# Splitting x unscaled for a two-part graph-attention product, with its factor moved into the weights

### What is the reference?

```python
Wh = x @ W.T
s_i = Wh @ r[:256, 0]
s_j = Wh @ r[256:, 0]
e = s_i[:, None] + s_j[None, :]
e = jnp.where(e >= 0, e, 0.2 * e)
e = jnp.where(adj == 0, -jnp.inf, e)
out = jax.nn.softmax(e, axis=1) @ Wh
out = jax.nn.gelu(out, approximate=False)
y = x + out
mean = jnp.mean(y, axis=-1, keepdims=True)
var = jnp.var(y, axis=-1, keepdims=True)
return (y - mean) / jnp.sqrt(var + 1e-5)
```

### What does the change do?

x is rounded to float32r as it is, without V; the border column for the denominators is one. ScalarE writes the negated high part of x, and a DMA issued by GpSimd adds x to it, which leaves the low part. V goes into the weights instead: ScalarE scales while it rounds, and VectorE multiplies by V and subtracts the high part in one operation per tile. The high-by-low matmul takes 256 columns instead of 258. The product with W is made in three float32r matmuls for six of the eight row tiles, from parts of W and of the transposed sums. The first adjacency tiles are laid out in the order in which they are loaded, the first gate comes between the factors X and V, and four idle matmuls stand in place of two after the row factors are spread.

```diff
-        self.nc.scalar.copy(self.m.hT[:, v % self.SLOTS, :], self.transposed(v)).then_inc(self.hTc, 1)
+        hT = self.m.hT_hi if v in self.by_parts else self.m.hT
+        self.nc.scalar.copy(hT[:, v % self.SLOTS, :], self.transposed(v)).then_inc(self.hTc, 1)
+
+    def act_round_w(self, act):
+        self.nc.scalar.copy(self.m.wT_hi[:], self.m.wT_in[:]).then_inc(self.w_hi, 1)
+
+    def dve_low_w(self, dve):
+        dve.wait_ge(self.w_hi, 1)
+        self.nc.vector.tensor_tensor(self.m.wT_lo[:], self.m.wT_in[:], self.m.wT_hi[:].bitcast(F32),
+                                     ALU.subtract).then_inc(self.w_lo, 1)
+
+    def dve_low_transposed(self, dve, v):
+        dve.wait_ge(self.hTc, v + 1)
+        if v >= self.SLOTS:
+            dve.wait_ge(self.wh, v - self.SLOTS + 1)
+        self.nc.vector.tensor_tensor(self.m.hT_lo[:, v % self.SLOTS, :], self.transposed(v),
+                                     self.m.hT_hi[:, v % self.SLOTS, :].bitcast(F32),
+                                     ALU.subtract).then_inc(self.hT_lo, 1)
 
     def act_gelu(self, act, v):
...
+    def pe_product_by_parts(self, pe, v):
+
+        pe.wait_ge(self.hT_lo, v + 1)
+        pe.wait_ge(self.w_lo, 1)
+        for b in range(self.c.FB):
+            high = self.m.hT_hi[:, v % self.SLOTS, bass.ts(b, P)]
+            low = self.m.hT_lo[:, v % self.SLOTS, bass.ts(b, P)]
+            self.nc.tensor.matmul(self.product(v), high, self.m.wT_hi[:, b, :], start=(b == 0), stop=False)
+            self.nc.tensor.matmul(self.product(v), high, self.m.wT_lo[:, b, :], start=False, stop=False)
+            last = self.nc.tensor.matmul(self.product(v), low, self.m.wT_hi[:, b, :], start=False,
+                                         stop=(b == self.c.FB - 1))
+        last.then_inc(self.wh, 1)
+
...
             def load_x(g):
                 if g - OWN >= XR:
-                    sp.wait_ge(Vx_ready, GT * (g - XR + 1))
+                    wait_for_low_x(sp, g - XR)
+                    sp.wait_ge(s_ready, GT * (g - XR + 1))
                 at = (g - OWN) % XR
...
+            for g in range(1, NG):
+                pool.wait_ge(x_neg_ready, g)
+                pool.dma_start(x_lo[:, g % WR, split(g), :], x_split(g), accum_op=ALU.add).then_inc(
+                    x_lo_added[g % WR], 16)
...
             def factors(g):
 
                 act.wait_ge(s_ready, GT * g + GT)
-                if g == VR:
-                    act.wait_ge(multiplied, FULL)
-                elif g > VR:
-                    act.wait_ge(Vx_lo_ready, g - VR)
                 v = slice(GT * g, GT * g + GT)
                 nc.scalar.activation(X[:, v], m.S[:, v], ACT.Exp, bias=shift[:], scale=1.0 - ALPHA).then_inc(X_ready, 1)
-                nc.scalar.activation(Vx[:, g % VR, :, c.F], m.S[:, v], ACT.Exp, scale=ALPHA).then_inc(V_ready, 1)
+                if g == 0:
+                    gate(0)
+                if GT * g < PLAIN_TILES:
+                    v = slice(GT * g, min(GT * g + GT, PLAIN_TILES))
+                    nc.scalar.activation(Vx[:, v, c.F], m.S[:, v], ACT.Exp, scale=ALPHA).then_inc(Vx_V_ready, 1)
+                if GT * g + GT > PLAIN_TILES:
+                    v = slice(max(GT * g, PLAIN_TILES), GT * g + GT)
+                    nc.scalar.activation(V[:, v], m.S[:, v], ACT.Exp, scale=ALPHA).then_inc(V_ready, 1)
 
             def scale_x(k):
                 g, t = k // GT, k % GT
-                act.wait_ge(V_ready, g + 1)
-                nc.scalar.activation(Vx[:, g % VR, t, 0:c.F], x_tile(g, t), ACT.Copy,
-                                     scale=Vx[:, g % VR, t, c.F:c.F + 1]).then_inc(Vx_ready, 1)
+                act.wait_ge(Vx_V_ready, g + 1)
+                nc.scalar.activation(Vx[:, k, 0:c.F], x_tile(g, t), ACT.Copy,
+                                     scale=Vx[:, k, c.F:c.F + 1]).then_inc(Vx_ready, 1)
 
             def high_x(g):
-                act.wait_ge(Vx_ready, GT * g + GT)
-                if g == 1:
-                    act.wait_ge(consts, 2)
+                wait_for_x(act, g)
                 if g > WR:
                     act.wait_ge(multiplied, c.last_step_of(g - WR) + 1)
-                nc.scalar.copy(Vx_hi[:, g % WR], Vx[:, g % VR]).then_inc(Vx_hi_ready, 1)
-
-            def scaled_group(g):
-                factors(g)
-                for t in range(GT):
-                    scale_x(GT * g + t)
-                high_x(g)
+                nc.scalar.copy(x_hi[:, g % WR, split(g), 0:c.F], x_split(g)).then_inc(x_hi_ready, 1)
+
+            def negated_x(g):
+                act.wait_ge(x_hi_ready, g)
+                nc.scalar.mul(x_lo[:, g % WR, split(g), :], x_hi_read[:, g % WR, split(g), 0:c.F],
+                              -1.0).then_inc(x_neg_ready, 1)
 
             def high_weights(i):
-                act.wait_ge(weighted, c.weighings(i))
-                if i >= FULL + PH:
-                    act.wait_ge(multiplied, i - PH + 1)
-                nc.scalar.copy(P_hi[:, i % PH, filled(i)], weights_at(i)).then_inc(hi_ready, 1)
+                for t, tile in enumerate(tiles_of(i)):
+                    act.wait_ge(weighted, c.weighings(i - 1) + t + 1)
+                    act.wait_ge(V_ready, STEPS[i][0] // GT)
+                    if i >= PLAIN + PH:
+                        act.wait_ge(multiplied, i - PH + 1)
+                    nc.scalar.activation(P_hi[:, i % PH, tile], weights_at(i)[:, tile], ACT.Copy,
+                                         scale=V[:, STEPS[i][0] + t:STEPS[i][0] + t + 1]).then_inc(hi_ready, 1)
...
             gate(3)
             scale_x(3)
+            high_x(1)
             row_factors(1)
+            negated_x(1)
             for i in range(GT, FULL):
                 gate(i)
             row_half(1)
-            scaled_group(1)
+            factors(1)
             gate(FULL)
             gate(FULL + 1)
-            gate(FULL + 2)
-            for i in range(FULL, NS):
+            for i in range(PLAIN, NS):
                 k = STEPS[i][0]
                 g = k // GT
                 high_weights(i)
-                if k == GT:
-                    gate(FULL + 3)
-                elif k == GT + 1:
-                    factors(2)
-                    scale_x(2 * GT)
-                elif k == GT + 2:
-                    gate(TWO)
-                    scale_x(2 * GT + 1)
-                elif k == GT + 3:
-                    scale_x(2 * GT + 2)
-                    scale_x(2 * GT + 3)
-                    high_x(2)
-                    gate(TWO + 1)
+                if i < TWO:
+                    gate(i + 2)
+                    if i == FULL + 1:
+                        high_x(2)
+                        factors(2)
+                    if i == FULL + 2:
+                        negated_x(2)
                 else:
                     for load in range(gates_due(i - 1), gates_due(i)):
                         gate(load)
-                    if k % GT == 0 and g < NG - 2:
+                    if k % GT == 0 and g < NG - 2 or i == NS - 4:
                         factors(g + 1)
-                        scale_x(GT * g + GT)
-                        scale_x(GT * g + GT + 1)
-                    elif k % GT == 2:
-                        scale_x(GT * g + GT + 2)
-                        scale_x(GT * g + GT + 3)
                         high_x(g + 1)
-                    elif g == NG - 2 and i < NS - 2:
-                        scaled_group(g + 1)
+                        negated_x(g + 1)
...
             def low_weights(i):
-                dve.wait_ge(hi_ready, i - FULL + 1)
-                if i >= FULL + PH:
+                if i >= PLAIN + PH:
                     dve.wait_ge(multiplied, i - PH + 1)
-                nc.vector.tensor_tensor(P_lo[:, i % PH, filled(i)], weights_at(i), P_hi_read[:, i % PH, filled(i)],
-                                        ALU.subtract).then_inc(lo_ready, 1)
-
-            def low_x(g):
-                dve.wait_ge(Vx_hi_ready, g)
-                nc.vector.tensor_tensor(Vx_lo[:, g % WR], Vx[:, g % VR], Vx_hi_read[:, g % WR],
-                                        ALU.subtract).then_inc(Vx_lo_ready, 1)
+                for t, tile in enumerate(tiles_of(i)):
+                    dve.wait_ge(hi_ready, c.parts(i - 1) + t + 1)
+                    nc.vector.scalar_tensor_tensor(out=P_lo[:, i % PH, tile], in0=weights_at(i)[:, tile],
+                                                   scalar=V[:, STEPS[i][0] + t:STEPS[i][0] + t + 1],
+                                                   in1=P_hi_read[:, i % PH, tile],
+                                                   op0=ALU.mult, op1=ALU.subtract).then_inc(lo_ready, 1)
 
...
-            scores(range(2 * GT, 3 * GT))
-            due = 3 * GT
-            for i in range(FULL, NS):
+            due = 2 * GT
+            for i in range(PLAIN, NS):
                 k = STEPS[i][0]
                 if i == TWO:
                     low_weights(i - 1)
                 weigh(i)
```

(167 more changed lines are left out.)

31 lines of the change are left out of this document (20 added, 11 removed).

### Where does the old version spend its time?

One profiled execution on the slowest core, in us unless ns is written; L12 is line 12 of the kernel. 1 busy time (PEld: TensorE's weight loads), 2 busy tenths in 40 slices (PEclk: granted clock), 3 DMA queues, 4 the chain that ended last, 5 costly groups with the idle time before them and its releaser, 6 DMA issues.

```text
span 222.2 us, 4144 instructions; the slowest of 8 cores (219.8 to 222.2 us)
## 1 busy us (share of the span) xinstructions
PE 210.2 (95%) x1596; PEld 202.8 (91%) x1596; DVE 198.4 (89%) x315; ACT 179.7 (81%) x231; POOL 5.1 (2%) x18
## 2 busy tenths in 40 slices
PE   8879999699999999999999999999999999999980
PEld 7568899689999999999999999999999999999960
DVE  0566999999999999999999999999999999993682
ACT  2276999999998979797979797999999996463452
POOL 1000000000000000000000000000000000000131
PEclk9969999999999999999999999999999999999996
DMA  5999999999968675675848484849950000000022
GB/s 101 199 387 301 280 379 323 294 328 347 313 252 283 192 276 197 224 251 189 280 147 289 140 301 127 307 143 299 344 189 0 0 3 0 0 3 0 30 91 75
DMA packets 8789, 43.80 MB, mean 197 GB/s; under 512 B 960, under 2 KB 2240, under 8 KB 4800
## 3 DMA queue, kind: packets, MB, share of 16 engines
q1 hardware_dynamic: 8768, 43.52, 60.3%
HBM read 42.47 MB, written 1.05 MB: 196 GB/s over the span
## 4 chain that ended last, share of the span: by engine, by line
PE 78%; DVE 9%; DMA 4%; issue 3%; ACT 2%; POOL 0%; SPq 0%; POOLq 0%; DVEq 0%; ACTq 0%
PE acc L747 26%; PE acc L739 23%; PE acc L740 23%; DMA adj_in<-adjT 4%; PE acc L721 3%; DVE P_lo L612 3%; DVE weights L603 2%; PE acc L166 2%; DVE Vx_lo L617 1%; DVE products L581 1%; ACT gates L424 1%; ACT Vx L441 1%; PE acc L159 1%; ACT Vx_hi L450 0%; DVE stats L186 0%
## 5 line engine op out<-in xcount | busy, mean ns | idle before, releaser
L739 PE MATMUL acc<-Vx_hi,P_hi 128*128 128x258 f32 x480 | 117.1, 284 | 1.7 <-ACT P_hi L462 1.7
L740 PE MATMUL acc<-Vx_lo,P_hi 128*128 128x258 f32 x480 | 116.5, 282 | 0.0
L739 PEld LDWEIGHTS acc<-Vx_hi,P_hi 128*128 128x128 f32 x480 | 91.0, 190 | 2.2 <-DVE Vx_lo L617 1.9
L740 PEld LDWEIGHTS acc<-Vx_lo,P_hi 128*128 128x128 f32 x480 | 90.6, 189 | 0.1
L603 DVE SCALAR_TENSOR_TENSOR weights<-R_row,X,gates 128x1024 f32<-128x1024 f32 (+1 forms) x73 | 80.0, 1157 | 2.7 <-ACT gates L424 1.7
L612 DVE TENSOR_TENSOR P_lo<-weights,P_hi 128x2048 fp32r<-128x2048 f32 (+1 forms) x32 | 69.8, 2180 | 0.0
L462 ACT CAST P_hi<-weights 128x2048 fp32r<-128x2048 f32 (+1 forms) x32 | 57.6, 1801 | 14.5 <-DVE weights L603 14.5
L747 PE MATMUL acc<-Vx_hi,P_lo 128*128 128x258 f32 x480 | 65.0, 286 | 0.4 <-DVE P_lo L612 0.4
L424 ACT ACTIVATE gates<-adj_in 128x2048 uint8<-128x2048 int32 (+2 forms) x40 | 61.8, 1562 | 1.8 <-DMA adj_in<-adjT 1.8
L747 PEld LDWEIGHTS acc<-Vx_hi,P_lo 128*128 128x128 f32 x480 | 60.1, 189 | 2.2 <-DVE P_lo L612 1.4
L441 ACT ACTIVATE Vx<-x_in,Vx 128x256 f32<-128x256 f32 x56 | 25.4, 501 | 0.5
(11 more groups left out here) (60 smaller groups left out, 76.4 us busy)
## 6 DMA issues: line engine op xcount, KB each, us to landing
adj_in<-adjT SPq DMA_DIRECT2D x31, 1024.0 KB, 7.1
x_in<-x SPq DMA_DIRECT2D x14, 512.0 KB, 8.4
x_res<-x SPq DMA_DIRECT2D x2, 512.0 KB, 8.3
out<-y SPq DMA_DIRECT2D x8, 128.0 KB, 2.1
adj_in<-adjT SPq DMA_DIRECT2D x2, 256.0 KB, 9.1
adj_in<-adjT SPq DMA_DIRECT2D x1, 512.0 KB, 10.3
w_in<-Wr SPq DMA_DIRECT2D x1, 258.0 KB, 3.4
wT_in<-WT SPq DMA_DIRECT2D x1, 256.0 KB, 12.3
```

What stands on the lines that cost most here:

```text
L739: nc.tensor.matmul(m.acc[:, v, 0:WC], weight, Vx_hi[:, g % WR, place, :], start=False, stop=False)
L740: nc.tensor.matmul(m.acc[:, v, 0:WC], weight, Vx_lo[:, g % WR, place, :], start=False, stop=False)
```

### How long did it take before?

| what | value |
|---|---|
| median of 3 runs | 223.59 us (222.2 to 223.78) |
| profiled execution, its own time | 224.01 us |
| its span on the slowest core | 222.2 us |
| TensorE matmul busy | 210.2 us, 95% |
| VectorE busy | 198.4 us, 89% |
| ScalarE busy | 179.7 us, 81% |
| GpSimd busy | 5.1 us, 2% |
| DMA | 43.80 MB, mean 197 GB/s |
| chain that ended last | TensorE 78%, VectorE 9%, DMA 4% |

### What was expected?

The prediction took TensorE as the bound, VectorE close behind. Relief 1.6 us, first stage 1.2, fewer columns 0.3 and W's product 0.4 summed to 3.5 us saved, giving 220.0 us, range 217.0 to 224.0.

### What happened to the run time?

The edit cost 1.1% of the run time.

The kernel after takes 225.37 us (median of 4, 225.13 to 225.61) against 223.03 us of the kernel before on the same chip: ratio 1.0114, interval 1.0073 to 1.0156. It is slower, by some 2.3 us.

A forecast was written before the change was run, and what follows sets the result against it.

The forecast's parts named there:

- relief returns at most 3 us, 1.6 counted: Mid-kernel: relieving VectorE lets TensorE's matmuls go from 121.5 to 119.0 ns each, about 3 us at most; 1.6 us counted.
- the cut from 258 to 256 columns in a third of the matmuls: Split matmuls: a third of them lose two of 258 columns, counted as 0.3 us saved.
- VectorE's four fused operations for the low weights: VectorE, low part of the weights: four fused operations replace two subtractions of 2,318 ns, an estimated 0.3 us more.
- ScalarE comes out even: ScalarE drops four scalings of 501 ns and gains a negation and two more starts: about even.
- The first stage gives 1.2 us back: First stage, 20 to 45 us: VectorE has two low parts less, four scores later; of TensorE's 1.7 us idle, 1.2 return.
- Each add is issued more than one group, 11.6 us, ahead: Fifteen adding DMAs of 512 KB: issued over 11.6 us ahead, a plain load landing in 8.4 us, so mostly they fit.
- W's product in three float32r matmuls, 0.4 us: W's product: two exact matmuls become six at 0.12 us, 0.14 us for each of six tiles, mostly eaten; 0.4 us counted.
- The strongest way to the other side: Adds starve adjacency loads, land late; TensorE waits 0.5 us per group, 3 at start: 229 us; over 1% slower: 0.11.

### Why was the prediction wrong?

The forecast was 220.0 us, 3.5 us faster; the kernel after took 225.37 us against 223.03, slower by 1.1%. The main cause is the adding DMA at the start of the split work: on the slowest core it lands 11.4 us after its issue, and the first two are issued only 8.6 and 7.9 us before TensorE needs them. TensorE stands for 2.8 and 3.7 us, and needs 1.5 us more at half clock behind the second wait, 8.0 us on that core. That eats the whole gain: with two low parts of x made by VectorE, the other adds issued earlier and the second cost removed, the kernel took 216.19 us against 222.45, 6.3 us faster. The second cost makes the kernel slower instead of even: 2.2 us at the end, for a jump over code that is never run.

- **TensorE is the bound, with VectorE behind; relief returns at most 3 us, 1.6 counted.** Too small: from start to start, a matmul went from 121.7 to 119.3 ns between 70 and 100 us and from 122.4 to 119.3 between 100 and 130, 3.0 to 3.9 us over 1,250. That includes the cut from 258 to 256 columns in a third of the matmuls, counted apart as 0.3 us. The bound of 3 us rested on a misreading: it compared 247 matmuls in 30 us with 84 in 10 us near the end, and both counts include matmuls already under way. From start to start the kernel before has 122.4 ns near the end, on the core that was read, and so no faster pace where VectorE is less busy. VectorE's four fused operations for the low weights took 1,282 ns each, 0.5 us more than the two subtractions, where 0.3 was counted. VectorE is still marked busy all of the time from 70 to 130 us, so its busy share did not show how much room there was. No run separates its lighter load from the new order of the matmuls, so that the relief is what gave the pace is not shown.
- **ScalarE comes out even.** Right: busy 177.6 us against 179.7.
- **The first stage gives 1.2 us back.** It did so up to the first add: TensorE was ready for the first split product at 26.1 us, as a mean over the cores, where the kernel before started it at 27.4 (the new order of the first gates is in this too). The wait then put the start at 29.1 us. On the slowest cores TensorE's idle time from 20 to 45 us grew from 1.7 to 6.5 us, all of it in the waits for two adds.
- **Each add is issued more than one group, 11.6 us, ahead, and a load of its size lands in 8.4 us, so mostly it fits.** (A group is four tiles, 96 matmuls.) This step failed, on both numbers. On the slowest core the adds land in 11.4 us beside the loads while the DMA engines are full, and in 4.6 us once the loads have ended; and the first add is issued only 8.6 us ahead on every core, the second 7.8 to 11.4 us. From the fourth on, all are more than 11.6 us ahead and none is waited for. The Trainium skill ("DMA: Bandwidth & Descriptors", section "SWDGE vs HWDGE vs iDMA") says that inside a DMA engine the software and hardware queues are served in turn; the two landing times agree with a queue that shares its engines. With the adds issued 5 us earlier, two low parts made by VectorE and the jump shortened, the kernel took 216.19 us, against 221.61 with all of this but the earlier issue: 5.4 us for the moment of issue, with the same bytes and a fourth buffer (5.1 us if each is taken by its ratio to the kernel before). With two low parts by VectorE and the adds issued as in the change, the wait only moved to the third add (3.1 to 4.2 us).
- **W's product in three float32r matmuls, 0.4 us.** Right: for the first four row tiles together TensorE needs 2.9 us instead of 3.3 (16 matmuls became 24), and for the next two it is even. From the first transposes to the start of the last VectorE operation the mean over the cores fell by more, from 19.3 to 18.4 us, but most of the rest is in split products that lie in that stretch too.
- **The strongest way to the other side: adds that land late, half a microsecond in every group and 3 us at the start, 229 us.** Late adds were what struck, with the size and place off: nothing in later groups, 4.2 to 6.6 us and the clock over the first three. Starved adjacency loads were not: they landed later (13.0 us against 7.1), yet on the slowest core ScalarE waited 0.5 us for them, against 1.8 before.
- **What was not in the sum at all: the end.** The change doubles the DMA starts in the general part, a branch that is not taken on these inputs, and the prediction has no term for it. SyncE's time from the landing of the stores to its last instruction went from 0.5 to 3.2 us. In the kernel before, with nothing but these DMA starts doubled, it is 2.8 us and the kernel took 225.19 us against 222.99; in the kernel after with them halved again it is 0.6 us and the kernel took 223.8 us.

### What carries over to other kernels?

When work moves from an engine to a DMA, compare the landing time with the time from issue to need at the place where the lead is smallest, which is the start, and with the load that the queues carry there; a landing time read from a freer stretch is too short. If it doesn't fit, issue it earlier or give the first few to an engine; later ones may fit by themselves, where the issuing engine gets ahead, as here from 8.6 us to 14 to 16. And count the code that a branch skips: here 64 more DMA starts in it cost 2.2 us at the jump, as nothing else was left to hide them.

### What did the runs show that I had not expected?

- 64 DMA starts that are never run cost 2.2 us at the end of a 223 us kernel.
- A wait of 3.7 us by TensorE had a second price: matmuls 0.21 us apart instead of 0.12, that is 1.2 GHz instead of 2.4, and 1.5 us more. Not every such wait had it: with two low parts made by VectorE and the branch short, one core waited 3.6 us and its granted clock stayed at 1.00 from 45 to 70 us, while the other seven fell to 0.86 or 0.93.
- A VectorE that the windows show as busy 30.00 of 30 us was not what held TensorE in the kernel after: from 70 to 100 us TensorE's matmuls stood 119.3 ns apart from start to start, and 119.3 from 185 to 195 us too, where VectorE had a third of its time free.
- An add from SBUF to SBUF took 1.7 times the DMA engines' time per byte of a load from HBM (2.3% against 1.3% of the span per MB).
